# Feed-forward blocks 0 and 1 within the last steps of the first stage, root and scatters of a block in a row, tile 0 loaded first

### What is the reference?

```python
def reference(x, ctx_1024, ...):
    # x, ctx_1024: (128, 64, 128) f32
    x = _layernorm(x + attn(x))             # low-rank q and kv, rotary, 16 heads, 4 kv heads, causal
    x = _layernorm(x + xattn(x, ctx, ctx))  # 16 heads, strided mask (stride 32)
    x = _layernorm(x + ffn(x))
    return x

def ffn(x, W1, b1, W2, b2, Wg, bg):         # 4 experts, 128 -> 512 -> 128
    gate_logits = jnp.einsum('bld,de->ble', x, Wg) + bg
    idx = jnp.argmax(jax.nn.softmax(gate_logits, axis=-1), axis=-1)
    h = jnp.einsum('bld,edf->belf', x, W1) + b1[None, :, None, :]
    h = jax.nn.gelu(h, approximate=False)
    y = jnp.einsum('belf,efd->beld', h, W2) + b2[None, :, None, :]
    onehot = jax.nn.one_hot(idx, N_EXPERTS, dtype=x.dtype)
    return jnp.einsum('beld,ble->bld', y, onehot)
```

### What does the change do?

It moves block steps 0 and 1 behind steps 72 and 75 of the first stage on PE, ACT, DVE and POOL, and gives block 1's output another bank; calls `schedule()` after block step 2 instead of 0; lets POOL scatter each block right after its root, each tile of 128 rows after its own normalisation; and loads tile 0 ahead of the second part of the constants (`gmask` joins the first part), with ScalarE's loads of the small weights held back until the latent weights are there and one copy of a single element ahead of the first step.

```diff
@@ -41,6 +41,7 @@
 DUMMY = EXPERTS * REGION
 SPARE = EXPERTS - 1
 SURE_TILES = 52
+BLOCKS_IN = (72, 75)
 SURE_AT = 64
 SURE = (SURE_TILES * P - EXPERTS * (BLOCK - 1) + BLOCK - 1) // BLOCK
 ROW = 132
@@ -242,7 +243,7 @@
 
 
         ps0, ps1, ps2, ps3, ps4, ps5, ps6, ps7 = [ctx.enter_context(nc.psum_tensor(f"ps{n}", [P, 512], F32)) for n in range(8)]
-        bA, bE, bC, bD = ps2, ps4, ps6, ps3
+        bA, bC, bD = ps2, ps4, ps6
         hid = [ps1, ps5, ps7, ps0]
 
         names = """qkv rc rs vb qk kr qT qTc kx mk0 mk1 mk2 mk3 scores
@@ -271,6 +272,14 @@
             for j in range(BLOCKS + skew):
                 step(j, j % UB, j // UB)
 
+        def all_steps(eng, step, block_step, skew):
+            for t in range(TILES + SKEW):
+                step(t, t % UNROLL, t // UNROLL)
+                if t in BLOCKS_IN:
+                    block_step(BLOCKS_IN.index(t), BLOCKS_IN.index(t), 0)
+            for j in range(len(BLOCKS_IN), BLOCKS + skew):
+                block_step(j, j % UB, j // UB)
+
         block = ctx.enter_context(nc.Block())
 
 
@@ -280,12 +289,13 @@
             sp.dma_start(wqb_s[:], wqb).then_inc(lat_loaded, 16)
             sp.dma_start(wkvaT_s[:], wkvaT).then_inc(lat_loaded, 16)
             sp.dma_start(wkvb_s[:], wkvb).then_inc(lat_loaded, 16)
-            rot = _C["sin"][1]
+            rot = _C["gmask"][1]
             sp.dma_start(cst[:, 0:rot], consts[:, 0:rot]).then_inc(rot_loaded, 16)
+            sp.dma_start(xT[0][:], xT_t[0]).then_inc(xT_loaded[0], 16)
             sp.dma_start(cst[:, rot:], consts[:, rot:]).then_inc(cst_loaded, 16)
 
             def step(t, k, i):
-                if live(t):
+                if live(t) and t > 0:
                     after(sp, S.qkv, t - 4)
                     sp.dma_start(xT[k % 4][:], xT_t[t]).then_inc(xT_loaded[k % 4], 16)
                 u, s = t - RESIDUAL_LAG, k - RESIDUAL_LAG
@@ -521,18 +531,17 @@
                     mm(ps1[:, 0:P], W.Wk, cT[s % 4][:], start=True, stop=True)
                     mm(ps1[:, P:2 * P], cT[s % 4][:], W.Wv, start=True, stop=True).then_inc(S.kv, 1)
 
-            steps(pe, step)
-
-            after(pe, S.attn, TILES - 1)
-            after(pe, S.vc, TILES - 1)
-            after(pe, S.q2c, TILES - 1)
-            after(pe, S.s5, TILES - 1)
-            after(pe, S.pd, TILES - 1)
-            after(pe, S.x2p, TILES - 1)
-            after(pe, S.LG, TILES - 1)
-            after(pe, S.base, TILES // 4 - 1)
-
             def block_step(j, k, i):
+                if j == 0:
+                    after(pe, S.attn, TILES - 1)
+                    after(pe, S.vc, TILES - 1)
+                    after(pe, S.q2c, TILES - 1)
+                    after(pe, S.s5, TILES - 1)
+                    after(pe, S.pd, TILES - 1)
+                    after(pe, S.x2p, TILES - 1)
+                if j == 2:
+                    after(pe, S.LG, TILES - 1)
+                    after(pe, S.base, TILES // 4 - 1)
                 x_, h_, z_ = j, j - 1, j - 2
                 hw_ = wr[(k - 1) % 4]
                 hg = gl[(k - 1) % 2]
@@ -569,7 +578,7 @@
                     for q in range(BK):
                         down(q)
 
-            block_steps(pe, block_step, 1)
+            all_steps(pe, step, block_step, 1)
 
 
         @block.scalar
@@ -578,6 +587,7 @@
             act.dma_start(bk_c[:], brow[0:1, 0:E].rearrange("o (p c) -> (o p) c", c=1)).then_inc(bcol_loaded, 16)
             act.dma_start(bq_c[:], brow[0:1, E:2 * E].rearrange("o (p c) -> (o p) c", c=1)).then_inc(bcol_loaded, 16)
             act.dma_start(b2_c[:], wpack[:, :, WCOLS - FC - 1:WCOLS].rearrange("e p c -> p e c")).then_inc(bcol_loaded, 16)
+            act.wait_ge(lat_loaded, 64)
             act.dma_start(wsm[:], wsmall).then_inc(bb_loaded, 16)
             act.dma_start(bout_b[:], brows[0:1, :].broadcast_to([P, E])).then_inc(bb_loaded, 16)
             act.dma_start(bo_b[:], brows[1:2, :].broadcast_to([P, E])).then_inc(bb_loaded, 16)
@@ -588,6 +598,7 @@
                 act.dma_start(pd[i][0:4 * H, :], consts[0:4 * H, clo:chi]).then_inc(pads_loaded, 16)
                 act.dma_start(w5[i][:, 5 * H:], consts[:, wlo:whi]).then_inc(pads_loaded, 16)
             act.wait_ge(S.setup_p, 4)
+            cp(b2_r[0:1, 0:1], padrows[0:1, 0:1])
 
             def setup(t):
                 if t == 1:
@@ -688,8 +699,6 @@
                     after(act, S.qT, u)
                     cp(qTk[s % 2][:], ps3[:, 0:2 * P]).then_inc(S.qTc, 1)
 
-            steps(act, step)
-
             def block_step(j, k, i):
                 h_ = j - 1
                 if live(h_, BLOCKS):
@@ -700,7 +709,7 @@
                         nc.scalar.activation(gl[(k - 1) % 2][:, fc, :], hid[fc][:], ACT.Gelu,
                                              bias=wr[(k - 1) % 4][:, FF + FC * E + fc:FF + FC * E + fc + 1]).then_inc(S.gelu_done, 1)
 
-            block_steps(act, block_step, 1)
+            all_steps(act, step, block_step, 1)
 
 
         @block.vector
@@ -979,8 +988,6 @@
                 if live(u) and s % 4 == 3:
                     after(dve, S.gr, i * 2 + s // 4)
                     V.tensor_reduce(gt[s // 4 % 2][:], gr[s // 4 % 2][:].rearrange("p (t e) -> p t e", e=EXPERTS), AX.X, ALU.max).then_inc(S.gt, 1)
-
-            steps(dve, step)
 
 
             def block_step(j, k, i):
@@ -1012,16 +1019,15 @@
                 if live(z_, BLOCKS):
                     after(dve, S.rstd3_done, z_)
                     for q in range(BK):
-                        m = V.tensor_scalar(on[(k - 2) % 4][:, q, :], rr[k % 2][:, q, :], mv3[k % 2][:, q, 0:1], rstd3[k % 2][:, q:q + 1],
-                                            ALU.subtract, ALU.mult)
-                    m.then_inc(S.on_done, 1)
+                        V.tensor_scalar(on[(k - 2) % 4][:, q, :], rr[k % 2][:, q, :], mv3[k % 2][:, q, 0:1], rstd3[k % 2][:, q:q + 1],
+                                        ALU.subtract, ALU.mult).then_inc(S.on_done, 1)
 
             def block_step_and_schedule(j, k, i):
                 block_step(j, k, i)
-                if j == 0:
+                if j == 2:
                     schedule()
 
-            block_steps(dve, block_step_and_schedule, 2)
+            all_steps(dve, step, block_step_and_schedule, 2)
 
 
         @block.gpsimd
@@ -1106,30 +1112,18 @@
                     tt(cs[s % 4][:].rearrange("p (h d) -> p h d", h=H), V[s % 4][:].rearrange("p (h d) -> p h d", h=H),
                        w5[s % 2][:, 0:H].unsqueeze(2).broadcast_to([P, H, DH]), ALU.mult).then_inc(S.cs, 1)
 
-            steps(pool, step)
-
             def block_step(j, k, i):
                 z_ = j - 2
-
-                def scatter(b, kb):
-                    carry(pool, cst_loaded)
-                    after(pool, S.on_done, b)
-                    after(pool, S.ids_done, b)
-                    for q in range(BK):
-                        Q.indirect_dma_start(out, bass.IndirectOffsetOnAxis(ids[kb % 4][:, q:q + 1], 0), on[kb % 4][:, q, :], None,
-                                             bounds_check=TOKENS - 1, oob_is_err=False).then_inc(stored[kb % 4], 16)
-
                 if live(z_, BLOCKS):
-                    after(pool, S.on_done, z_ - 1)
-                    after(pool, S.ids_done, z_ - 1)
                     after(pool, S.ve3_done, z_)
                     tt(rstd3[k % 2][:], ve3[k % 2][:], K.half[:, 0:BK], ALU.pow).then_inc(S.rstd3_done, 1)
-                if live(z_ - 1, BLOCKS - 2):
-                    scatter(z_ - 1, k - 3)
-                if isinstance(z_, int) and z_ >= BLOCKS - 2:
-                    scatter(z_, k - 2)
-
-            block_steps(pool, block_step, 2)
+                    after(pool, S.ids_done, z_)
+                    for q in range(BK):
+                        after(pool, S.on_done, z_ * BK + q)
+                        Q.indirect_dma_start(out, bass.IndirectOffsetOnAxis(ids[(k - 2) % 4][:, q:q + 1], 0), on[(k - 2) % 4][:, q, :], None,
+                                             bounds_check=TOKENS - 1, oob_is_err=False).then_inc(stored[(k - 2) % 4], 16)
+
+            all_steps(pool, step, block_step, 2)
             for k in range(4):
                 pool.wait_ge(stored[k], 16 * BK * len(range(k, BLOCKS, 4)))
```

### What did one profiled run look like?

The page is one execution under the profiler, slowest core; times in us unless marked ns, Lnnn a source line. Parts: engine busy times, 40 slices in busy tenths (PEclk is TensorE's granted clock), DMA queues, the critical chain, the costliest instruction groups (busy, mean ns, idle before and its releaser), DMA issues. The chain is left out here.

```text
span 690.8 us, 19335 instructions
## 1 busy us (share of the span) xinstructions
PE 628.0 (91%) x6050; PEld 509.7 (74%) x6050; DVE 554.4 (80%) x2582; ACT 510.9 (74%) x1935; POOL 459.4 (66%) x785
## 2 busy tenths in 40 slices
PE   3689999999999999999999999997868999999960
PEld 2367888888888888888888888886755777777650
DVE  1569999999999999999999999997754565565540
ACT  1689999999999999999999999995522433433410
POOL 3445657787777777777777777774654466666673
PEclk9999999999999999999999999998967999999995
DMA  4101011111111111111111111102603544554210
GB/s 124 37 16 36 25 31 38 33 49 33 38 43 33 45 35 33 48 33 41 40 33 47 34 37 44 33 26 73 181 17 109 147 148 142 169 150 128 72 33 8
DMA packets 43831, 42.15 MB, mean 61 GB/s; under 512 B 7934, under 2 KB 35621, under 8 KB 43730
## 3 DMA queue, kind: packets, MB, share of 16 engines
q1 hardware_dynamic: 37408, 31.77, 16.3%
q0 software_dynamic: 4480, 8.53, 3.7%
q10 hardware_dynamic: 1842, 0.61, 0.5%
HBM read 30.47 MB, written 11.20 MB: 60 GB/s over the span
## 5 line engine op out<-in xcount | busy, mean ns | idle before, releaser
L700 ACT ACTIVATE gl<-ps,wr 128x512 f32<-128x512 f32 x76 | 52.1, 687 | 85.1 <-PE ps L543 83.4
L1096 POOL DMA_INDIRECT routed_rows<-x,ipos x64 | 67.6, 1056 | 55.9 <-POOL x L1093 54.9
L1101 POOL TENSOR_TENSOR kx<-qTk,cst 128x512 f32<-128x512 f32 x64 | 66.6, 1041 | 47.5 <-ACT qTk L689 44.0
L1119 POOL DMA_INDIRECT out<-on,ids x76 | 75.1, 988 | 23.6 <-issue 23.0
L543 PE MATMUL ps<-xrT,wr 128*128 128x512 f32 x152 | 70.6, 608 | 0.9 <-DVE xrT L1011 0.9
L549 PE MATMUL ps<-wr,gl 128*128 128x128 f32 x608 | 71.3, 275 | 0.1
L549 PEld LDWEIGHTS ps<-wr,gl 128*128 128x128 f32 x608 | 69.5, 192 | 0.8 <-issue 0.5
L676 ACT ACTIVATE pr<-ps,nmx 128x64 f32<-128x64 f32 x256 | 62.8, 372 | 0.0
L666 ACT ACTIVATE pr<-ps,nmx 128x64 f32<-128x64 f32 x256 | 60.1, 330 | 0.4 <-DVE nmx L904 0.4
L1067 POOL TENSOR_TENSOR rstd<-ve,cst 128x1 f32<-128x1 f32 x64 | 36.1, 564 | 21.5 <-DVE ve L835 21.3
L543 PEld LDWEIGHTS ps<-xrT,wr 128*128 128x128 f32 x152 | 28.2, 196 | 29.9 <-issue 29.9
(11 more groups left out here) (202 smaller groups left out, 2260.8 us busy)
## 6 DMA issues: line engine op xcount, KB each, us to landing
wr<-wpack SPq DMA_DIRECT2D x19, 514.5 KB, 3.4
xr<-routed_rows SPq DMA_DIRECT2D x19, 264.0 KB, 2.7
xT<-xT_in SPq DMA_DIRECT2D x64, 64.0 KB, 2.3
x_in<-x SPq DMA_DIRECT2D x64, 64.0 KB, 2.1
cT<-cT_in SPq DMA_DIRECT2D x64, 64.0 KB, 2.0
routed_rows<-padrows SPq DMA_DIRECT2D x7, 264.0 KB, 2.5
b2b<-b_rows SPq DMA_DIRECT2D x19, 64.0 KB, 3.4
out<-on,ids POOLq DMA_INDIRECT x76, 2.2
```

What stands on the lines that cost most here:

```text
L700: nc.scalar.activation(gl[(k - 1) % 2][:, fc, :], hid[fc][:], ACT.Gelu, bias=wr[(k - 1) % 4][:, FF + FC * E + fc:FF + FC * E + fc + 1]).th ...
L1096: Q.indirect_dma_start(xs, bass.IndirectOffsetOnAxis(ipos[s // 4 % 2][:, (s % 4):(s % 4) + 1], 0), x2[s % 8][:], None, bounds_check=DUMMY ...
L1101: tt(kx[s % 2][:].rearrange("p (b g k) -> p b g k", b=2, g=G), qTk[s % 2][:, P:2 * P].rearrange("p (b k) -> p b k", b=2).unsqueeze(2).broa ...
L1119: Q.indirect_dma_start(out, bass.IndirectOffsetOnAxis(ids[kb % 4][:, q:q + 1], 0), on[kb % 4][:, q, :], None, bounds_check=TOKENS - 1, oob ...
```

### How long did it take before?

| what | value |
|---|---|
| median of 3 runs | 692.88 us (692.46 to 694.93) |
| the profiled execution, its own time | 692.62 us |
| its span in the profile | 690.8 us |
| PE busy | 628.0 us (91%) |
| DVE busy | 554.4 us (80%) |
| ACT busy | 510.9 us (74%) |
| POOL busy | 459.4 us (66%) |
| PE busy, 100 to 400 us | 298.13 of 300 us |
| PE busy, 510 to 520 us | 5.75 of 10 us, granted clock 0.50 |
| PE busy, 560 to 640 us | 80.00 of 80 us |
| PE busy, 670 us to the end | 0 |

### Did it help?

The edit hardly moved the run time (-0.46%).

The changed kernel takes 689.76 us (median of 20 runs, 687.59 to 693.76) where the kernel before takes 693.02 us (20 runs): a ratio of 0.9954, with a 95% interval of 0.9941 to 0.9967. That is 3.3 us or 0.46% faster. The profiled execution has a span of 687.8 us after 690.8 us.

| event | before, us | after, us | difference |
|---|---|---|---|
| fourth tile's projection starts | 26.92 | 23.14 | -3.8 |
| last tile's normalised rows transposed | 518.22 | 515.00 | -3.2 |
| block 0's hidden matmuls start | 523.91 | 518.49 | -5.4 |
| block 1's hidden matmuls start | 533.59 | 528.90 | -4.7 |
| block 3's hidden matmuls start | 548.48 | 547.14 | -1.3 |

A forecast was written before the change was run, and what follows sets the result against it. TensorE was taken to set the pace in the feed-forward stage at about 7.44 us a block; -2.5 (start) - 1.9 (drain) + 3.1 (wait) + 0.8 (clock) - 4.0 (tail) = -4.5, so 688.4 us, range 684.8 to 692.0.

The forecast's parts named there:

- Start: Before the feed-forward stage: tile 0 loaded ahead of the constants, ScalarE's table load out of its chain: 2.5 us less.
- Drain: End of the first stage: block 0's transposes fall into the gate wait, its hidden matmuls start earlier: 1.9 us less.
- Wait for block 3's rows: Feed-forward stage: schedule behind block 0's normalisation brings block 3's rows at 545.7, wanted at 542.6; TensorE stands still 3.1 us.
- Clock behind that wait: TensorE may lose its clock for a moment after standing still for block 3's rows: 0.8 us more, an estimate.
- Tail: After TensorE's last block, only POOL works: last root's wait goes, first scatter waits for one tile: 4.0 us less.
- The feared half microsecond for each scatter's own wait: Rival, all 17 further blocks: scatter waits add half a microsecond each, POOL limits at about 9 us, about 712; slower 0.09.

### Why the prediction came out as it did

The prediction was 4.5 us faster, and the kernel became 3.3 us faster, or 0.46%: that is within 0.5%, to which the prediction gave 0.31, against 0.60 for faster than that. The main cause is the start: with the start's edits alone the kernel took 689.04 us, a ratio of 0.9945 to the kernel before, and with the whole change 0.9954. What the drain and the tail gave, a new wait in the middle took back. That the sum came out near is in part luck: the tail gave 2.3 us less than predicted, and a start larger by 0.9 and, in the profiled run, a clock that did not fall (0.8) hid most of that.

- **Start, predicted 2.5 us, measured 3.4.** From the first gate ranks up to the last stretch of full tiles the two traces stand 3.4 us apart. The prediction held that loading tile 0 first and taking the table load out of its chain gives this, and that POOL's wait for the constants keeps the gain from being more. But the constants came 1.4 us earlier themselves (9.43 us after 10.86), and tile 0's last copy on ScalarE then followed ScalarE's own row, which ended at 11.38, and not POOL's, which ended at 11.06. What the prediction did not price is holding ScalarE's small weights back until the latent weights are there: without that hold the latent weights and the constants came later, and tile 0's last copy on ScalarE 1.0 to 1.8 us later (one trace). That the small weights share the way with the others' transfers is the likely reason, not a shown one. For the early table load no gain is shown: with that edit alone left out, the same copy came at 11.93 us, within the 11.29 to 12.09 of the traces that have it.
- **Drain, predicted 1.9 us, measured 2.2.** Block 0's transposes did fall into the wait for the gate; its hidden matmuls started 5.4 us earlier, of which 3.2 are the start's. In the profiled run 0.7 us went back at once, since the eight hidden matmuls took 6.57 us, after 5.83, at the lower clock; in three other kernels with the same drain they took 5.25 to 5.56, so that this is no price of the change.
- **Wait for block 3's rows, predicted 3.1 us, measured 3.12.** The schedule, now behind block 0's normalisation, gives SyncE the ends at 534.61, and the rows come 8.5 us later. With the schedule in DVE's idle time ahead of block step 1 the kernel took 685.13 us, a ratio of 0.9903: the ratios stand 3.5 us apart, so the wait was lost in full.
- **Clock behind that wait, predicted 0.8 us on top**, an estimate with no row behind it. In the profiled run it was nothing: a granted clock of 1.00 from 540 to 550 us. In two other kernels that wait for the same rows (3.05 and 2.78 us) the clock was 0.83 there, and the 32 matmuls behind it took 5.36 us in place of 3.74. The loss is about 1.6 us or none.
- **Tail, predicted 4.0 us, measured 1.7. This step failed.** The prediction took away the whole wait of the last root, 3.8 us, added 0.8 for a first scatter that waits for one tile and not four, and granted 0.6 for POOL being late. The first scatter did come 1.06 us sooner behind the root (1.25 after 2.31), but the lateness cost 3.05. In a row, root (POOL's `rstd`, 1.05), wait for the normalised tile and wake-up (1.25), and four scatters (1.41, then three of 0.97, each 0.30 behind the one before) make 7.5 to 7.6 us a block, and TensorE takes 7.44. And as long as POOL is on time the row is longer still: DVE then takes its copy of a later block's transposes ahead of the normalisation, and POOL's first scatter starts 2.26 us or more behind the root. So POOL lost 1.1 us at once, by block 2's root (1.20 us behind its variance after 0.1), and then about 0.12 us a block over 16 blocks, 3.0 us together. The prediction named the row, "about 7.5 us, as long as a TensorE block", as a danger, and did not follow what a row that is a little longer than a block adds up to. At the end POOL's last root was 2.06 us late and DVE, which waits for the roots, a further 1.06. The order of before, put back into the changed kernel, took 691.38 us, 1.7 us more, so the row is a gain, but a small one. With one scatter kept back behind the next root, so that POOL has work while it waits, the roots stood 7.44 us apart, the tail became 4.8 us shorter than before in place of 1.7, and the kernel took 686.04 us.
- **The feared half microsecond for each scatter's own wait** did not come: scatters stand 0.30 us apart as before, because the tile was long normalised when POOL came to ask.

The 1.41 us of the first scatter belongs to that row too. It starts at 659.28, inside DVE's add of 659.10 to 659.78, whose inputs are both in SBUF; the last block's first scatter, with no such add beside it, takes 1.03. Block 0's first scatter shows both: 1.03 where DVE computes the schedule beside it, and 1.41 with the schedule moved earlier, where it starts (533.91) inside the add (from 533.73). By the Trainium skill's page "SBUF — State Buffer" (section "Who interferes with whom") such an add contends with a GpSimd instruction that reads SBUF, and the order of issue decides which of the two is held up. The traces agree for the scatter: before, a scatter that started at 657.97, ahead of the add at 658.42, took 0.98 us. They do not show the add held up in that case; it took 0.68 us both times.

### What carries over to other kernels?

Before an engine off the critical path is given its steps in a row, add up one turn, with every wait inside it, and hold it against the turn of the engine that sets the pace: a turn that is 0.1 us too long is invisible in the busy shares (POOL was at 68%), and is paid in full at the end. Do so for the engine on time as well as late, since what it waits for can differ: here its first turn on time cost 1.1 us. Keep one piece of older work behind the step that must wait. And when a small step is moved later in one engine's program, look up who waits for its result on another engine; here a schedule moved by two block steps cost as much as the start had won.

### What did the runs show of the hardware?

- A scatter on POOL whose wait is already met starts 0.2 to 0.3 us behind the instruction before it; one that has to wait for DVE's tile starts 1.25 us behind the root, although DVE begins 0.04 us behind the root and takes 0.34 us a tile. So some 0.87 of the 1.25 us pass after the tile is ready. That this is POOL's preparation of the scatter, which otherwise goes on beside its earlier work, is an inference.
- A wait of TensorE at full clock of 3.12 us was followed by a granted clock of 1.00 over the 10 us around it in one trace, waits of 3.05 and 2.78 us by 0.83 in two others.
- ScalarE's table load took 1.28 us on an idle ScalarE, and the first copy after it began 0.01 us behind its end (13.19 + 1.28, then 14.48, in the kernel before).
- With the same start program the constants reached POOL between 8.56 and 10.35 us in five traces.
